# A windowed-attention layer done by images instead of by half-images, with its transposes moved between the two halves of the scores

## The edit

The first layer becomes a function of its own, `window_attention`. Its steps still number units, but what belongs to a whole image is done once in two steps:

- The PSUM banks 0 and 1 become one tensor `image_banks` [128, 2, 512]. q, k and v of a unit go into one bank: one matmul of 288 columns for a unit, two in a row for an image, in even steps only.
- Squares (384 elements), sum, bound, Ln, Exp, the three Newton operations and the scaling run once for an image on twice the elements. The division by the row sums runs once for an image.
- v is copied by four instructions of 96 elements for an image, in place of eight of 48; there are three value buffers of twice the size, in place of two.
- `qT` and `kT` are one tile, doubled (`qkT`), and one ACT instruction of 768 elements copies both.
- The stack transposes of unit n+1 stand between the two halves of the scores of unit n.
- The values product takes 32 stationary columns in place of 64: 24 matmuls for a unit in place of 12, in four column groups in place of two.
- The output projection follows the values in the odd step; the loop runs three images per pass, still over steps 4 to 27.

```diff
+    def pe_project(pe, b):
+        if image(b):
+            at_least(pe, q["xnT_ready"], b + 1)
+            at_least(pe, q["qk_ready"], b)
+            at_least(pe, q["v_ready"], b)
+            for k in range(PER_IMAGE):
+                last = pe.matmul(image_banks[:, k, 0:3 * C], xnT[:, k * P:(k + 1) * P], w_qkv[:], start=True, stop=True)
+            last.then_inc(q["qkv_ready"], 1)
...
+    def pe_values(pe, n, b, k, buffer):
...
+            for h2 in range(pairs):
+                at = base + pair_of[h2] * 2 * vd
+                for w in range(NQB):
+                    rows = slice(w * QBLOCK, (w + 1) * QBLOCK)
+                    last = pe.matmul(o_bank[rows, at:at + 2 * vd], probsT[:, h2, rows],
+                                     vals[buffer][:, 2 * k + w // 2, pair_of[h2], :], start=True, stop=True)
...
+    def pe_step(pe, b, k, third):
+        n = 2 * b + k
+        pe_first_row_groups(pe, n, k)
+        pe_stacks(pe, n + 1, 1 - k)
+        pe_second_row_groups(pe, n, k)
+        pe_probs_transpose(pe, n - 1, 1 - k)
+        if k == 0:
+            pe_project(pe, b + 2)
+        else:
+            pe_output_transpose(pe, b - 1)
+        pe_shift(pe, n, k)
+        pe_bias(pe, n + 1, 1 - k)
+        if k == 0:
+            pe_values(pe, n - 1, b - 1, 1, (third - 1) % 3)
+        else:
+            pe_values(pe, n - 1, b, 0, third)
+            pe_output_project(pe, b - 1)
...
+    def act_step(act, b, k, third):
+        n = 2 * b + k
+        ahead = (third + 2) % 3
+        if k == 1:
+            act_norm_guess(act, b + 2)
+        act_transposed_stacks(act, n + 1, 1 - k)
+        if k == 0:
+            act_stacks(act, n + 3, b + 1, 1)
+        else:
+            act_values(act, b + 2, ahead, 0)
+        act_copy_probs(act, n - 1, 1 - k)
+        if k == 0:
+            act_squares(act, b + 2)
+        else:
+            act_values(act, b + 2, ahead, 1)
+        act_exp(act, n, k)
+        if k == 1:
+            act_stacks(act, n + 3, b + 2, 0)
...
+    def dve_step(v, b, k, third):
+        n = 2 * b + k
+        if k == 0:
+            if not isinstance(b, int) or b > -2:
+                dve_normalise(v, b + 2)
+            dve_residual(v, b - 2)
+            dve_max(v, n, k)
+            dve_copy_probs(v, n - 1, 1 - k)
+            dve_statistics(v, b - 2)
+            dve_sum_squares(v, b + 2)
+            dve_bound_squares(v, b + 2)
+            dve_divide(v, b - 1)
+            return
+        dve_max(v, n, k)
+        dve_copy_probs(v, n - 1, 1 - k)
+        dve_output(v, b - 1)
+        dve_root(v, b + 2)
+        dve_scale(v, b + 2)
...
-            steps(v, a0["dve"], -1, 0)
+            window_steps(v, a0["dve"], -2, 0)
             setup["dve_images"](v, range(14, B))
             setup["dve_group_sums"](v, 1)
-            steps(v, a0["dve"], 0, 1)
+            window_steps(v, a0["dve"], 0, 1)
```

More of the change, by code:

```diff
@@ L127, in build @@
         setup = loads_and_tables(nc, sb, sem, a, s)
-        layers = [attention(nc, sb, sem, s, layer) for layer in range(2)]
+        layers = [window_attention(nc, sb, sem, s), attention(nc, sb, sem, s)]
         whole_program(nc, s, setup, layers, experts(nc, sb, sem, s, out))
@@ L624, in attention @@
+def attention(nc, sb, sem, s):
+    layer, L = 1, "1"
+    heads, d, pairs, slot = HEADS1, D1, PAIRS1, SLOT1
+    vwin, vstep, vd, keys, qrows, halo = NQB, QBLOCK, D1 + 1, NEAR, QBLOCK, QBLOCK
     half = heads // 2 * keys
-    qrows = KEYS if first else QBLOCK
-    halo = 0 if first else QBLOCK
     x_all, bank, score_banks = s["x_all"], s["bank"], s["score_banks"]
@@ L739, in pe_values @@
         if on(n - 1):
-            at_least(pe, q["probsT_copied_a"], n)
-            if first:
-                at_least(pe, q["probsT_copied_b"], n)
+            at_least(pe, q["probsT_copied"], n)
             at_least(pe, q["v_ready"], n)
@@ L751, in pe_values @@
                     rows = slice(w * qrows, (w + 1) * qrows)
-                    last = pe.matmul(o_bank[rows, pair_of[h2] * 2 * vd:(pair_of[h2] + 1) * 2 * vd],
-                                     probsT[:, h2, rows], buffer_of(k, odd, -1)[:, w, pair_of[h2], :],
+                    last = pe.matmul(o_bank[rows, h2 * 2 * vd:(h2 + 1) * 2 * vd],
+                                     probsT[:, h2, rows], buffer_of(k, odd, -1)[:, w, h2, :],
                                      start=True, stop=True)
@@ L760, in pe_project_qk @@
             at = halo + k * P
-            if k == 0 and (first or not on(n)):
+            if k == 0 and not on(n):
                 at_least(pe, q["xnT_ready"], b + 2)
@@ L765, in pe_project_qk @@
                       stop=True).then_inc(q["qk_proj_ready"], 1)
-    def pe_shift(pe, n, k):
-        if on(n):
-            at_least(pe, q["negmax_ready"], n + 1)
-            for g2 in range(2):
-                Sg = score_banks[k][:, g2, 0:half].rearrange("p (h j) -> p h j", j=KEYS)
-                last = pe.matmul(Sg, ident_bf[:],
-                                 negmax[:, g2 * heads // 2:(g2 + 1) * heads // 2, None].to_broadcast(
-                                     [P, heads // 2, KEYS]), start=False, stop=True, skip_group_check=True)
-            last.then_inc(q["shifted_ready"], 1)
     def pe_project_v(pe, u, k, x):
@@ L883, in act_exp @@
             at_least(act, q["shifted_ready"], n + 1)
-            if first:
-                nc.scalar.activation(probs[:].rearrange("p (g c) -> p g c", g=2), score_banks[k][:, :, 0:half],
-                                     ACT.Exp, scale=1.0 / (QK_SCALE0 * QK_SCALE0)).then_inc(q["probs_ready"], 1)
-            else:
-                nc.scalar.activation(probs[:].rearrange("p (t g j) -> p g t j", g=2, j=KEYS)[:, :, :, FAR:],
-                                     shifted[k][:].rearrange("p (g t) j -> p g t j", g=2),
-                                     ACT.Exp, scale=s["exp_scale1"][:, 0:1]).then_inc(q["probs_ready"], 1)
+            nc.scalar.activation(probs[:].rearrange("p (t g j) -> p g t j", g=2, j=KEYS)[:, :, :, FAR:],
+                                 shifted[k][:].rearrange("p (g t) j -> p g t j", g=2),
+                                 ACT.Exp, scale=s["exp_scale1"][:, 0:1]).then_inc(q["probs_ready"], 1)
     def act_transposed_stacks(act, n, k):
@@ L1121, in middle_steps, with window_steps, window_middle @@
             step(eng, 2 * i + odd, 1, odd)
+def window_steps(eng, step, first, end):
+    for n in range(first, end):
+        step(eng, n // 2, n % 2, n // 2 % 3)
+def window_middle(eng, step):
+    with eng.Fori(0, (B - 4) // 3) as i:
+        for j in range(3):
+            for k in range(PER_IMAGE):
+                step(eng, 3 * i + (2 + j), k, (2 + j) % 3)
 def whole_program(nc, s, setup, layers, moe):
```

498 lines of the change are left out of this document (303 added, 195 removed).

## The program it belongs to

```
qkv = xw @ qkv_w.T + qb                         # xw: 64 windows of 64 tokens
qn = q / max(norm(q), 1e-12);  kn = k / max(norm(k), 1e-12)
attn = einsum('whid,whjd->whij', qn, kn) * scale + bias + mask
attn = softmax(attn)
out = einsum('whij,whjd->whid', attn, v)
x1 = x + (out @ proj_w.T + proj_b)              # windows and shift undone
```

## Where the time went without the edit

| | us |
|---|---|
| median of 3 runs | 457.35 (452.26 to 459.0) |
| span of the profiled execution | 451.7 |
| PE busy | 406.7 (90%) |
| ACT busy | 347.4 (77%) |
| DVE busy | 344.2 (76%) |
| POOL busy | 124.6 (28%) |
| mean DMA | 27 GB/s |

### One profiled run, no edit

One profiled execution on the slowest core, in us unless ns is written; L12 is line 12 of the kernel. 1 busy time (PEld: TensorE's weight loads), 2 busy tenths in 40 slices (PEclk: granted clock), 3 DMA queues, 4 the chain that ended last, 5 costly groups with the idle time before them and its releaser, 6 DMA issues.

```text
span 451.7 us, 14565 instructions
## 1 busy us (share of the span) xinstructions
PE 406.7 (90%) x5198; PEld 311.8 (69%) x5198; DVE 344.2 (76%) x983; ACT 347.4 (77%) x920; POOL 124.6 (28%) x300
## 2 busy tenths in 40 slices
PE   4658799999999887999999988879999999999995
PEld 2346577777777765777777766668856777777773
DVE  3858788898888976788778886475677877777775
ACT  3548989899899875899999988446786777777773
POOL 5013234434434313334343335186020000000000
PEclk9999999999999999899999998579999999999999
DMA  7310000000000000000000000022002211311300
GB/s 208 73 59 2 2 2 0 0 0 0 0 0 0 2 3 1 3 4 0 0 0 0 0 1 2 1 80 63 0 19 75 87 53 36 89 39 49 87 17 17
DMA packets 7781, 12.15 MB, mean 27 GB/s; under 512 B 2099, under 2 KB 6601, under 8 KB 6982
## 3 DMA queue, kind: packets, MB, share of 16 engines
q1 hardware_dynamic: 7386, 11.60, 9.1%
q0 software_dynamic: 96, 0.07, 0.2%
q10 hardware_dynamic: 268, 0.08, 0.1%
HBM read 10.06 MB, written 1.68 MB: 26 GB/s over the span
## 4 chain that ended last, share of the span: by engine, by line
PE 45%; DVE 27%; ACT 14%; issue 10%; DMA 2%; DVEq 1%; POOL 0%; ACTq 0%; POOLq 0%
PE score_banks L1436 4%; PE score_banks L1433 4%; PE score_banks L1434 4%; DVE negmax L941 3%; PE score_banks L1422 3%; PE score_banks L1423 3%; PE score_banks L1424 3%; ACT qT L898 3%; PE bank L764 2%; ACT kT L899 2%; DVE sumsq L994 2%; PE bank L752 2%; PE score_banks L707 2%; PE bank L810 2%; PE bank L785 2%
## 5 line engine op out<-in xcount | busy, mean ns | idle before, releaser
L1585 DVE TENSOR_TENSOR hidden_lo<-hidden,hidden_hi 128x512 fp32r<-128x512 f32 x96 | 65.7, 686 | 22.6 <-ACT hidden_hi L1489 22.5
L1097 POOL TENSOR_TENSOR stack<-qk,ones 128x192 f16<-128x192 f32 x64 | 32.4, 506 | 152.2 <-DVE qk L1017 84.0
L1487 ACT ACTIVATE hidden<-score_banks 128x512 f32<-128x512 f32 x64 | 38.4, 599 | 24.6 <-PE score_banks L1424 18.8
L752 PEld LDWEIGHTS bank<-vals,probsT 128*64 128x64 f32 (+1 forms) x1536 | 35.1, 126 | 15.0 <-issue 13.3
L820 PE MATMUL score_banks<-perm,probs 128*128 128x128 f32 x288 | 42.5, 275 | 1.6 <-ACT probs L888 1.6
L764 PE MATMUL bank<-w_qkv,xnT 128*128 128x192 f32 x128 | 39.7, 393 | 4.3 <-DVE qk L1017 2.6
L752 PE MATMUL bank<-vals,probsT 128*64 128x18 f32 (+1 forms) x1536 | 41.4, 208 | 1.1 <-DVE x_all L981 0.6
L1436 PE MATMUL score_banks<-hidden_lo,w_hi 128*96 128x512 f32 x96 | 39.0, 406 | 1.9 <-DVE hidden_lo L1585 1.7
L1433 PE MATMUL score_banks<-hidden_hi,w_hi 128*96 128x512 f32 x96 | 39.3, 409 | 0.6 <-ACT hidden_hi L1489 0.6
L1434 PE MATMUL score_banks<-hidden_hi,w_lo 128*96 128x512 f32 x96 | 38.4, 400 | 0.0
L1489 ACT ACTIVATE hidden_hi<-score_banks 128x512 fp32r<-128x512 f32 x64 | 38.0, 593 | 0.0
(11 more groups left out here) (193 smaller groups left out, 1015.7 us busy)
## 6 DMA issues: line engine op xcount, KB each, us to landing
xT_all<-gate_scratch SPq DMA_DIRECT2D x8, 768.0 KB, 5.1
x_all<-in_x SPq DMA_DIRECT2D x4, 384.0 KB, 7.5
out<-moe_final SPq DMA_DIRECT2D x8, 192.0 KB, 2.0
w<-in_w SPq DMA_DIRECT2D x1, 579.0 KB
w<-in_w SPq DMA_DIRECT2D x1, 576.0 KB, 5.3
w_qkv<-in_w_qkv SPq DMA_DIRECT2D x2, 144.0 KB, 6.8
perm<-in_permutations SPq DMA_DIRECT2D x1, 256.0 KB, 2.8
bias_f<-col_scratch SPq DMA_DIRECT2D x8, 12.0 KB
```

The lines of the kernel that those rows point to most:

```text
L752: last = pe.matmul(o_bank[rows, pair_of[h2] * 2 * vd:(pair_of[h2] + 1) * 2 * vd], probsT[:, h2, rows], buffer_of(k, odd, -1)[:, w, pair_of ...
L1487: nc.scalar.activation(hidden[m % 2][:], h_bank[m % HBUF], ACT.Gelu)
L1585: v.tensor_tensor(hidden_lo[m % HBUF][:], hidden[m % 2][:], hidden_hi[m % HBUF][:], ALU.subtract).then_inc(q["hidden_lo"], 1)
```

## A guess before measuring

PE was taken as the bound (96% full), then one image's chain at 7.8 us instead of 8.42. Loop 7.4, filling -2.7 + 3.5 and drain .7 total 8.9 us: span 451.7 to 442.8, median 448.5, range 440 to 461.

## Measured

Faster: a run takes 2.9% less time than it did.

The changed kernel takes **443.5 us** (median of 4 runs, 442.57 to 444.04) against 458.2 of the kernel before on the same chip (452.26 to 459.64): a ratio of 0.971, 95% interval 0.965 to 0.978, faster. The profiled executions have spans of 441.5 and 451.7 us. The forecast was 448.5, range 440 to 461, with faster (.40) somewhat behind no change (.53).

A forecast was written before the change was run, and what follows sets the result against it.

The forecast's parts named there:

- Values: First layer's values product on PE: 48 smaller matmuls, priced per column, take .50 us a unit instead of .82.
- The rest must come from PE itself: First-layer loop: sparing DVE and ACT gives back at most .3 us of PE's waiting; further gain needs less PE work.
- Projection: q, k, v projection on PE: joined 288-column matmuls take 1.22 us an image instead of 1.36, .14 gained.
- Halves and stack: Score halves with stack transposes between on PE: .91 instead of .94 us a unit; wait hidden, tile changes added, .03 gained.
- The chain: One image's dependent steps, projection through norms, ACT's copies, bias and values to next projection: 7.74 us, above PE's 7.28.
- under .1 of slack: DVE's spare time behind its even step in the loop, under .1 us; the reason for adding .06 for hiccups.
- Loop: First layer's steady part: 12 images at 7.8 instead of 8.42 us, .62 each, 7.4 us gained.
- .06 for hiccups: Allowance added to the 7.74 us chain for DVE's small slack, making 7.8 us an image.
- Filling: Loop's start: unit 0's maximum at 33.5 instead of 30.77, 2.7 us lost; steps 0 to 3 give 3.5 back.
- Drain: Steps 28 to 31: values and halves .34 each, half hidden by DVE's layer norm sums; .7 us gained.
- Behind: Second layer and experts, after the first layer's drain: nothing changes, 0 us gained.
- The distance to the median: Runs' median taken to stay 5.65 us above the profiled span, so a span of 442.8 becomes 448.5 us.

The follow-up runs named there:

- before_values32: The kernel before with only the first layer's values product split to 32 stationary columns; 452.0 us, ratio .989 to the kernel before.
- experiment 2: The kernel before with only the first layer's values product split to 32 stationary columns (48 matmuls a unit); 452.0 us, ratio .989 to the kernel before.
- experiment 4: The changed kernel with each unit's projection in two matmuls again (192 and 96 columns), units still one behind the other; 446.5 us, ratio .977 to the kernel before.
- experiment 3, stacks_behind: The changed kernel with the next unit's stack transposes behind the second score half again; 448.4 us, ratio .982 to the kernel before.
- experiment 6: The changed kernel with ACT's copy of probsT put ahead of both value copies in the odd step; 443.8 us, ratio .975 to the kernel before.
- all_three: The changed kernel with input normalised an image earlier, ACT's probsT copy ahead of the value copies, and setup work moved behind unit 0's maximum; 439.7 us, ratio .969.
- Experiments 7 and 8: The changed kernel with image 1's input normalised earlier (440.2 us); then also late statistics and group norm behind step 0 (437.7 us, overwrites sums, wrong result).

## Looking back

### Why the prediction was right, and where it was not

**Values: right.** Forecast .50, measured .53, that is 11 ns from start to start. The price per column from two other shapes held. The floor of about 25 ns that the Trainium skill gives (TensorE: Matmul & The Clock Gate, section "Wait — 56ns, not 53.3ns?") would, as an estimate for 48 of them, have made 1.2 us of it; the trace disagrees, in after and in before_values32 alike.

**"The rest must come from PE itself": the step that failed in the reading of before.** I read 35.8 busy us of 40 as room on DVE. Start to start its queue has one idle place of .25 in an image: experiment 2 shortened PE by .6 an image and won .03, where my list gives PE's .6 to the image. I costed DVE's and ACT's shorter lists at nothing as queues; the joined norms alone, undone, cost .36 an image. The gain is of both parts together, and neither alone gives it.

**Projection: mis-sized.** 1.22 forecast, .97 measured; against the 1.36 of before joining is .09 and the other .30 goes with the place (experiment 4), which a price by columns from the earlier trace rows can't see.

**Halves and stack: the piece right (.91 forecast, .87 measured), its worth on PE too high and its worth in all too low.** .03 a unit forecast. The transposes behind the second half take .71 in place of my .65, so on PE only .01 is left (.87 + .71 against .93 + .66 in experiment 3). Undone it costs .14 a unit all the same, because ACT gets its copy later, which I had not priced.

**The chain: right in the wait it named**, the odd step's bias behind ACT's copy of probsT, **and by luck in its sum (7.74 against 7.73)**. From the projection to the squares it takes 1.17 (101.56 to 102.73) where I had 1.38, and the output projection, now between the values and the products, takes .62 (107.09 to 107.71) where I had .42: two errors of .2 that cancel. And it is one of two chains that end together: the other is the maximum, DVE's half of the copy and the output's copy in the odd step. Shortening the first alone gave nothing (experiment 6). That DVE has under .1 of slack behind its even step was as forecast: it ends the division at 104.67 and has started the odd step's maximum at 104.65, .12 behind the start of the transposes that follow the second half.

**Loop: 7.4 forecast, 10.1 measured** between bias 5 and bias 29. Twelve images at .71 are 8.5; .09 of each is my .06 for hiccups and rounding of the chain. The other 1.6 is at the ends: before's first images take 8.67 and 8.77, and its last 9.56, where DVE does the layer norm's sums (seven instructions from 152.09 to 153.53 in its trace) with no slack to take them. In after the image with these sums takes 7.76: they stand where every other image has an input to normalise, and there is none left. In all_three that place is empty in every image, and the sums cost .57 again (8.28).

**Filling: the wrong step.** +.8 forecast, -3.8 measured. The maximum was forecast at 33.5 and came at 36.2, so 5.5 were lost there, not 2.7. Of the 3.5 us that I let steps 0 to 3 give back, 1.0 had come by the bias of unit 4 (35.46 against 30.99) and 1.7 by that of unit 5. I had priced image 1's chain, but not what stands in DVE's order ahead of its first link: the second layer's tables, seven statistics and the bias split, then the last two images' statistics ahead of the maximum. Experiments 7 and 8 give back 3.0 and 5.5 by order alone.

**Drain: .7 forecast, 1.45 measured.** **Behind: 0 forecast, 2.4 measured**, and nothing shows it to be the change's: the tail varies from 283.0 to 287.5 over fourteen profiles without regard to the kernel, 283.7 in before_values32 against 287.1 in before.

**The distance to the median.** I kept 5.65 us between span and median; it is 2.0 in after, and these 3.65 are most of the 5.0 by which 448.5 missed 443.5. In every recorded run the time lies 1.76 to 1.95 above that run's own span; the rest of the 5.65 was that the profiled execution of before was a quick one, which is no property of the kernel to be carried over. The kernel before scatters from 450.5 to 466.3 over all its runs, after from 442.6 to 444.0 in its only four runs. Two parts of the scatter are seen in the profiles, the tail and the start: the first input stands at 16.5 to 16.6 us in five profiles and at 18.1 to 19.0 in nine. Why before's runs scatter more stays open. The same limits what medians say: between kernels that were not run side by side, 2 us are not shown.

### What to carry to other kernels

When several engines are 85 to 95% busy, judge each by its starts, not by its busy share: DVE was 90% busy here with a single idle place in an image. Then a cut on one engine may give nothing and the same cut together with another's much; test them apart and together before calling either useless. And when work is joined into larger pieces, look up what stands ahead of the joined piece in every queue during the filling, where a larger first piece waits for all of it.

### Hardware behaviour that I had not expected

- 48 matmuls of 32 stationary and 18 moving columns (f32) in .53 us, 11 ns from start to start.
- The granted clock in a view did not tell how fast TensorE ran in the filling. For 30 to 40 us the windows view gives .67 for after and 1.00 for stacks_behind, and the same projection takes 2.29 us in both, twice its time in the loop (1.14); the bias ahead of unit 1 takes .53 in both, .32 in the loop. By the rows both kernels ran at the lower level (1.2 GHz) up to about 42 us. After stayed there to 44.5 (maxima .85 against .57, values .85 against .61), and that cost nothing: PE then waits for ACT ahead of the bias of unit 4 (1.20 and 1.28), which stands at 52.01 and 51.99. The rows are of after and of stacks_behind:

```profile
36.33 2.29 PE L655 MATMUL image_banks<-w_qkv,xnT 128*128 128x288 f32 x4 [3.41 <-DVE xnT L933]
36.40 2.29 PE L655 MATMUL image_banks<-w_qkv,xnT 128*128 128x288 f32 x4 [2.79 <-DVE xnT L933]
```

- The program's start has two places about 2 us apart, and nothing was changed ahead of it: 16.5 to 16.6 or 18.1 to 19.0 us to the first input.
